# Four visits instead of two for the products with V, and the turned score pair ahead of the row pair, in an attention tower

### Which function is being tuned?

```python
sb = jnp.einsum('bhnqd,bhnkd->bhnqk', qb, kb) + bias[:, None]      # scores within the band
sg = jnp.einsum('bhsd,bhgd->bhsg', q, kg)                          # scores of the global key
probs = jax.nn.softmax(jnp.concatenate([sg, sb_flat], axis=-1), axis=-1)
out = jnp.einsum('bhnqk,bhnkd->bhnqd', pb, vb).reshape(b, H, s, dh)
out = out + jnp.einsum('bhsg,bhgd->bhsd', pg, vg)
```

### What does the change do?

The products with V are visited four times in eight steps, for one tile of 128 keys (four products) at each visit, at offsets 14, 16, 18 and 20 instead of two visits of eight products at 16 and 20. The counts of `pv_done` follow. In each step the turned score pair stands directly behind its band mask and ahead of the row pair, where it stood behind the row pair.

```diff
-        LOWER, PV, OUT_T, OUT_ROWS = 8, (16, 20), 21, 22
+        LOWER, PV, OUT_T, OUT_ROWS = 8, (14, 16, 18, 20), 21, 22
...
             quad, r = divmod(u, 2 * NT)
-            return 2 * quad + (1 if r < NT else 2)
+            return NT * quad + r // 2 + 1
...
-            def values(quad, part):
+            def values(quad, t):
                 n, q = divmod(quad, QUADS)
-                if part == 0 and quad:
+                if t == 0 and quad:
                     pe.wait_ge(o_free, quad)
-                for t in (2 * part, 2 * part + 1):
-                    bl = blocks(t)
...
+                bl = blocks(t)
+                u = quad * 2 * NT + 2 * t
+                for cc in range(2):
+                    for e in range(2):
+                        turned.wait_copied(pe, ("t", u + cc, e))
+                for h4 in range(QUAD):
+                    mm = pe.matmul(obank[32 * h4:32 * h4 + W17, bl[0] * P:bl[0] * P + len(bl) * P],
+                                   v[n % 2][:, t, QUAD * q + h4, :],
+                                   probT[slot(u + h4 // 2, h4 % 2)][:, 0:len(bl) * P],
+                                   start=(t == 0), stop=(t == NT - 1), skip_group_check=True)
                 mm.then_inc(pv_done, 1)
...
                 if has_pair(g - LAG_T):
                     tbanks = band_mask(g - LAG_T)
+                if has_pair(g - LAG_T):
+                    turned_scores(g - LAG_T, tbanks)
                 if has_pair(g):
                     n, c, i = row_pair(g)
...
                         scores.filled(mm, ("s", g, e))
-                if has_pair(g - LAG_T):
-                    turned_scores(g - LAG_T, tbanks)
...
-                for part in range(2):
-                    quad = quad_at(g, PV[part])
+                for t in range(NT):
+                    quad = quad_at(g, PV[t])
                     if quad is not None:
-                        values(quad, part)
+                        values(quad, t)
...
-                    act.wait_ge(pv_done, 2 * (quad + 1))
+                    act.wait_ge(pv_done, NT * (quad + 1))
```

More of the change, by code:

```diff
@@ L725, in _ @@
             ch = Chain(pool, pool_chain)
-            induced = fore.gpsimd(pool, v_left=(pv_done, [2 * QUADS * n for n in (ITEMS - 1, ITEMS)]))
+            induced = fore.gpsimd(pool, v_left=(pv_done, [NT * QUADS * n for n in (ITEMS - 1, ITEMS)]))
             def root(m, ln):
@@ L847, in _ @@
                             .then_inc(kones_in, 16)
-            induced = fore.scalar(act, probT_left=(pv_done, 2 * QUADS * ITEMS), kq_left=(qk_out, 64 * ITEMS),
+            induced = fore.scalar(act, probT_left=(pv_done, NT * QUADS * ITEMS), kq_left=(qk_out, 64 * ITEMS),
                                   xT_left=("v", ITEMS - 1, 1))
@@ L1024, in pieces @@
                     if m >= 2 and t == 0:
-                        dve.wait_ge(pv_done, 2 * QUADS * (m - 1))
+                        dve.wait_ge(pv_done, NT * QUADS * (m - 1))
                         dense.take(dve, ("v0", m - 2))
```

### What did one profiled run look like?

The page is one execution under the profiler, slowest core; times in us unless marked ns, Lnnn a source line. Parts: engine busy times, 40 slices in busy tenths (PEclk is TensorE's granted clock), DMA queues, the critical chain, the costliest instruction groups (busy, mean ns, idle before and its releaser), DMA issues. The chain is left out here.

```text
span 2216.3 us, 39247 instructions
## 1 busy us (share of the span) xinstructions
PE 1933.5 (87%) x11961; PEld 1292.7 (58%) x11961; DVE 1344.3 (61%) x4492; ACT 881.5 (40%) x1964; POOL 790.4 (36%) x1118
## 2 busy tenths in 40 slices
PE   6589999999999999999988768888776289999976
PEld 4234555555655556555655446566554179999973
DVE  2345665666655666556662546867765547777757
ACT  2144444444444444444432224656454123333334
POOL 0012322333213333123330221225767735555556
PEclk7579999999999999999987766988767589999995
DMA  6423443234442344423400224532221477677653
GB/s 162 75 49 52 74 73 62 43 45 74 73 67 56 53 72 73 74 45 44 59 21 30 49 67 88 109 67 61 55 62 38 138 241 239 222 230 229 194 164 123
DMA packets 118724, 207.72 MB, mean 94 GB/s; under 512 B 25396, under 2 KB 51510, under 8 KB 117992
## 3 DMA queue, kind: packets, MB, share of 16 engines
q1 hardware_dynamic: 105000, 183.86, 37.7%
q0 software_dynamic: 10176, 17.09, 2.3%
q10 hardware_dynamic: 3344, 4.26, 0.7%
HBM read 147.63 MB, written 64.66 MB: 96 GB/s over the span
## 5 line engine op out<-in xcount | busy, mean ns | idle before, releaser
L973 DVE CUSTOM_DVE_ANT_0 tower_masked<-seam_sbank,tower_band 128x258 f32<-128x258 f32 (+1 forms) x768 | 346.1, 487 | 156.2 <-PE seam_sbank L593 151.4
L2322 POOL DMA_INDIRECT scratch_yt<-experts_y,experts_rows x190 | 185.8, 978 | 182.6 <-DVE experts_y L2464 151.8
L865 ACT ACTIVATE seam_probT<-seam_tbank 128x384 f32<-128x384 f32 (+1 forms) x384 | 146.9, 434 | 239.0 <-PE seam_tbank L544 236.0
L865 ACT ACTIVATE tower_probT<-seam_tbank 128x384 f32<-128x384 f32 (+1 forms) x384 | 146.1, 432 | 159.0 <-PE seam_tbank L544 158.2
L514 PE MATMUL seam_dbank<-tower_oxT,tower_w 96*128 96x512 f32 x384 | 199.0, 642 | 10.7 <-ACT tower_oxT L902 9.2
L593 PE MATMUL seam_sbank<-seam_k_st,seam_q_st 49*128 49x258 f32 (+1 forms) x768 | 165.7, 427 | 27.2 <-POOL seam_k_st L781 14.8
L757 POOL TENSOR_TENSOR tower_glob<-tower_vglob,tower_pglob 128x136 f32<-128x136 f32 x96 | 39.8, 415 | 411.3 <-DVE x L996 209.9
L2380 PE MATMUL experts_ybank<-experts_w,experts_hid 128*128 128x128 f32 x1520 | 185.1, 275 | 0.0
L2368 PE MATMUL experts_hbank<-experts_zT,experts_w 128*128 128x256 f32 x760 | 183.5, 385 | 1.6 <-ACT experts_zT L2404 1.6
L2380 PEld LDWEIGHTS experts_ybank<-experts_w,experts_hid 128*128 128x128 f32 x1520 | 177.2, 192 | 0.1
L2417 ACT ACTIVATE experts_hid<-experts_hbank,experts_w 128x256 f32<-128x256 f32 x190 | 79.8, 471 | 206.6 <-PE experts_hbank L2368 206.6
(11 more groups left out here) (338 smaller groups left out, 3781.0 us busy)
## 6 DMA issues: line engine op xcount, KB each, us to landing
experts_w<-ew SPq DMA_DIRECT2D x95, 578.0 KB
scratch_qk<-seam_qk SPq DMA_DIRECT2D x64, 384.0 KB, 3.6
seam_q_st<-scratch_qk SPq DMA_DIRECT2D x96, 192.0 KB, 8.7
seam_k_st<-scratch_qk SPq DMA_DIRECT2D x96, 192.0 KB, 12.2
experts_rows<-scratch_zs SPq DMA_DIRECT2D x95, 132.0 KB
scratch_kq<-seam_qk SPq DMA_DIRECT2D x8, 1024.0 KB, 5.2
experts_res<-scratch_yt SPq DMA_DIRECT2D x8, 1024.0 KB, 6.8
seam_q_st<-scratch_kq SPq DMA_DIRECT2D x48, 128.0 KB, 4.4
```

The costliest lines, as they stand in the source:

```text
L865: turned.copied(act.activation(probT[slot(u, e)][:, 0:n], bank[:, 0:n], ACT.Exp), ("t", u, e))
L973: scores.copied(dve.tensor_tensor_reduce(masked[:, group % 2, e, at:at + width(i)], bank[:, 0:width(i)], band[:, BAND_AT[i]:BAND_AT[i] + w ...
L2322: pool.indirect_dma_start(out=a["yt"], out_offset=bass.IndirectOffsetOnAxis(ap=rows[q % ZB][:, h, E:E + 1].bitcast(U32), axis=0), in_=y[q ...
```

### What were the times without the change?

| what | value |
|---|---|
| time, median of 3 | 2208.21 us (2202.03 to 2213.22) |
| the profiled execution | 2218.15 us, span 2216.3 us |
| TensorE busy, whole span | 1933.5 us (87%) |
| VectorE, ScalarE, GpSimd busy | 1344.3, 881.5, 790.4 us |
| TensorE busy from 110 to 1070 us | 929.72 of 960 us, granted clock 0.98 |
| TensorE busy from 1070 to 1260 us | 164.20 of 190 us, granted clock 0.82 |
| idle of TensorE ahead of L533, whole span | 29.1 us |

### What was predicted before the run?

The prediction took TensorE to bound the kernel from 110 to 1070 us. It summed 2208 - 15 (mask waiting) + 10 (added visits) + 2 (transfer wait) = 2205 us, with a range of 2188 to 2220 us.

### What happened to the run time?

The kernel needs nearly the same time, 0.46% less.

| | before | after |
|---|---|---|
| time, median of 20 runs each | 2211.41 us (2199.5 to 2234.14) | 2203.28 us (2188.52 to 2210.31) |
| ratio, 95% interval | | 0.9954 (0.9935 to 0.9972) |
| the profiled execution, its span | 2218.15 us, 2216.3 us | 2199.76 us, 2197.9 us |
| TensorE busy, 110 to 1070 us | 929.72 us | 950.61 us |
| idle of TensorE ahead of the mask (L533), whole span | 29.1 us | 12.3 us |

The kernel became about 0.5% faster, by some 10 us; the interval reaches from 6 to 14 us. The two profiled executions differ by more, 18.4 us, as that of before was one of the longer ones; from 1070 to 1260 us its granted clock was 0.82, after the change 0.90. Over whole executions the granted clock does not explain the gain: its mean was 0.885 in the 20 executions after and 0.887 in 29 of before.

What follows compares the result with a forecast made beforehand.

Steps and rivals of the forecast that it cites:

- TensorE bounds the stretch from 110 to 1070 us: From 110 to 1070 us TensorE is busy 929.7 of 960 us, other engines wait; only its own waiting can be won.
- 15 of 29.1 us of waiting at the band mask (L533) would go: At the band mask, TensorE's idle time, counted as 29.1 us with stretches outside, would shrink by about 15 us.
- the moved visits: Half the V products move from steps 0 and 4 into 2 and 6, filling a 0.63 us mask wait with 0.6 us.
- the first mechanism: Before the next band mask, the turned pair ends one row pair earlier, so ScalarE may start exponentials about 0.28 us sooner.
- the way to lose: ScalarE late from its own other work: earlier turned pair wins nothing, visits cost 10 us, transfer wait grows 4 us; 2222 us.
- The cost of 96 more visits: In the V products, leaving a visit costs TensorE about 0.10 us; 96 more visits cost about 10 us.
- The wait for the transfer of the maxima: At the turned pair, the wait for its last rows, 3.7 us before, would grow by about 2 us.
- the 2208 us it started from: Time of the whole kernel before the change, to which the forecast added its terms.

### Why the prediction came out near the time, and where its steps were off

The main cause of the measured 0.5% (ratio 0.9954, 0.9935 to 0.9972) is that two waits of TensorE per item of 24 steps (0.63 us in step 14 and 0.58 us in step 22) were filled with products with V that had stood elsewhere. With the four visits alone the kernel took 0.9967 of its time before (0.9942 to 0.9992), and an undisturbed item 67.87 us in place of 68.28; with the new order of the pairs alone it took 0.9992 (0.9975 to 1.0009), and the item stayed at 68.28 us.

- **TensorE bounds the stretch from 110 to 1070 us: right.** It was busy for 929.7 of 960 us before and 950.6 us after, and each microsecond of filled wait shortened the tower, less what the added visits cost.
- **15 of 29.1 us of waiting at the band mask (L533) would go, by an earlier turned pair and by the moved visits: the amount held, the first mechanism failed where the wait recurs.** The wait fell by 16.8 us, to 12.3 us. But the earlier turned pair wins nothing in the middle of the tower: with the new order alone 7.5 us of waiting at the mask stood between 200 and 1020 us, against 7.6 us before, and with the visits alone 0.9 us. Over the whole span the order alone left 22.7 us and the visits alone 17.2 us, so some 5 us of the 16.8 us went with the order, at the two ends of the tower; no gain in time is shown for them. In step 14 of an item ScalarE is not waiting for that pair. It stands behind VectorE's maximum over the global scores (0.68 us) and its own exponential of them (0.69 and 0.18 us) before it comes to the pair's exponentials; shortening the maximum by 0.40 us in the kernel before took the mask's wait from 0.63 to 0.24 us. The forecast named this as the way to lose, an earlier pair that wins nothing because ScalarE has other work; it was so, and the visit in step 14 hid the wait all the same.
- **A second wait was left out of the sum.** In step 22 of an item the transposed activations go through ScalarE before the first feed-forward product (L514) can start; that wait had been 7.5 us from 110 to 1070 us and 10.7 us in all. The visit in step 22 fills it too: 0.9 and 3.8 us remain. This is 6.9 us that the forecast did not count, the larger part of what it fell short by.
- **The cost of 96 more visits was sized at 0.10 us each, 10 us: it is 0.13 us, 12.5 us.** The 0.10 us was only what leaving a visit cost in one row. The distances from step to step give all of it: the products of 384 columns take 0.64 us less where they leave a visit and 0.77 us more where they make one of their own.
- **The wait for the transfer of the maxima (the extra rows of the turned pair) would grow by 2 us: it went from 3.7 to 2.8 us.** Whether the order lengthens it is not shown: with the order alone it was 4.4 us, and in the kernel with the shorter maximum and the old order 4.0 us. With the added visits between the transposition of the maxima and their use taken out of the changed kernel it was 7.8 us, 3.4 us of it in a single early wait, so these visits may have given the transfer time.

With the measured terms the sum is -16.8 - 6.9 + 12.5 - 0.9 = -12.1 us, a gain inside the measured 6 to 14 us; it is an estimate, as it counts each wait that went in full, those at the two ends of the tower too. In the middle of the tower alone it is 0.44 us for an item, which would be 7.0 us over 16 items. How much of the remainder lies in the first and the last item is left open: there the profiled executions differ by more than this among themselves. The forecast of 2205 us lay 3 us under the 2208 us it started from; the medians differ by 8 us. It was short by the wait in step 22 (6.9 us), the transfer (2.9 us) and the mask (1.8 us), and too low on the visits (2.5 us). In the middle of the tower the gain that it credited in part to the order came from the visits alone. That the time came out near is partly luck: the visits hid the wait although the mechanism named first did not work there, and the range of 2188 to 2220 us held the unchanged kernel's 2211 us as well.

### What carries over to other kernels?

On an engine that is busy nearly all the time, moving work pays only in the steps where it still waits: find each repeated wait, ask which engine's chain sets it, and put work of the busy engine there that has all its inputs. Splitting a batch has its own price per piece, 0.13 us here, so of the six added visits per item the two that stood in a wait (steps 14 and 22) paid for all, and three were pure cost; the sixth (step 18) may have covered a transfer, which is not shown. A producer moved earlier wins nothing while its consumer is held by something else.

### What did the runs show of the hardware?

Entering and leaving a short group of products on four 17-column tiles cost TensorE 0.13 us together (0.77 against 0.64 us for 384 columns, 0.56 against 0.43 us for 256), in each of the four moves of an item where no wait was filled, with a mean granted clock of 0.98 (so at 2.4 GHz nearly throughout). The Trainium skill's page "TensorEngine Tiling (Array Packing)", section "Tiling Modes", says that changing the tiling mode, not merely the tile, drains TensorE; the 0.13 us for each added visit agree with that, though no run here parts a drain from an unhidden weight load.
